# Attention's output projection: features on partitions, weight stationary, one turn per batch row

### What does this kernel compute?

```python
scores = jnp.einsum('bhid,bhjd->bhij', q, k) * scale
scores = jnp.where(causal, scores, -jnp.inf)
probs = jax.nn.softmax(scores, axis=-1)
out = jnp.einsum('bhij,bhjd->bhid', probs, v)
out = out.transpose(0, 2, 1, 3).reshape(batch, seq_len, NUM_HEADS * HEAD_DIM)
out = jnp.einsum('btd,od->bto', out, wo)
...
x = x + _L0_attn_ref(_layernorm(x, axis=-1), wq, wk, wv, wo)
```

### What was edited?

The output projection takes the weight as the stationary operand and the whole context (512 columns) as the moving one, so the result gathers with output features on partitions. Once per batch row, in stage 8, ScalarE copies the gathered bank to SBUF (`out_feat`), TensorE turns it in four 128x128 transposes into the same bank, and VectorE's sum with the residual waits for those. In stage 8 the output projection stands ahead of the V projection in TensorE's order; in the other stages it stays at the end.

```diff
--- before.py
+++ after.py
@@ -1051,6 +1051,7 @@
         probs = [sb(f"probs{a}", [P, P_COLS]) for a in range(2)]
         probs_t = [sb(f"probs_t{a}", [P, P_COLS]) for a in range(2)]
         ctx_t = sb("ctx_t", [P, S])
+        out_feat = sb("out_feat", [P, S])
         result = sb("result", [P, CH, P])
 
         score_bank = [bank(f"score{i}") for i in range(3)]
@@ -1073,6 +1074,7 @@
         inv_done, probs_ready = sem("inv_done"), sem("probs_ready")
         turned, turn_out_dve, turn_out_act = sem("turned"), sem("turn_out_dve"), sem("turn_out_act")
         mixed, ctx_out, projected = sem("mixed"), sem("ctx_out"), sem("projected")
+        out_copied, out_turned = sem("out_copied"), sem("out_turned")
         x_loaded, summed, stored = sem("x_loaded"), sem("summed"), sem("stored")
 
         block = ctx.enter_context(nc.Block())
@@ -1278,10 +1280,15 @@
                 pe.wait_ge(ctx_out, pair(b, n, 1, 1))
                 if n == 0:
                     pe.wait_ge(summed, b + 1)
+                pe.matmul(out_bank[:, :], w_o[:, n, :], ctx_t[:, :], start=(n == 0), stop=(n == PAIRS - 1),
+                          skip_group_check=True).then_inc(projected, 1)
+
+            def turn_result(b):
+
+                pe.wait_ge(out_copied, b + 1)
                 for c in range(CH):
-                    mm = pe.matmul(out_bank[:, c * P:(c + 1) * P], ctx_t[:, c * P:(c + 1) * P], w_o[:, n, :],
-                                   start=(n == 0 and c == 0), stop=(n == PAIRS - 1), skip_group_check=True)
-                mm.then_inc(projected, 1)
+                    mm = pe.transpose(out_bank[:, c * P:(c + 1) * P], out_feat[:, c * P:(c + 1) * P], ident[:, :])
+                mm.then_inc(out_turned, 1)
 
             inputs(halves[0])
             pe.wait_ge(w_ready, 8)
@@ -1315,11 +1322,15 @@
                     mix(b, n - 1)
                 if this:
                     turn(b, n, 0, (0, 1))
+                if n == PAIRS:
+                    project_out(b, n - 1)
                 if ahead:
                     project_v(nxt, pair(b, n + 1, 3, 2))
                 if this:
                     turn(b, n, 0, (2,))
-                if before:
+                if n == PAIRS:
+                    turn_result(b)
+                elif before:
                     project_out(b, n - 1)
 
             stages(pe, stage)
@@ -1394,6 +1405,9 @@
                     act.activation(ctx_t[:, :], ctx_bank[:, :], ACT.Copy).then_inc(ctx_out, 1)
                 if this:
                     turn_out(b, n, 0, 1)
+                if n == PAIRS:
+                    act.wait_ge(projected, pair(b, PAIRS, 1, 0))
+                    act.activation(out_feat[:, :], out_bank[:, :], ACT.Copy).then_inc(out_copied, 1)
                 if ahead:
                     take(v_tok[(n + 1) % 2][:, :, :], job, 2)
                 if this:
@@ -1503,7 +1517,7 @@
                 if this:
                     normalise(b, n, 1)
                 if n == PAIRS:
-                    dve.wait_ge(projected, pair(b, PAIRS, 1, 0))
+                    dve.wait_ge(out_turned, b + 1)
                     dve.wait_ge(x_loaded, b * 16 + 16)
                     dve.tensor_tensor(out=result[:, :, :], in0=out_bank[:, :].rearrange("p (c d) -> p c d", c=CH),
                                       in1=result[:, :, :], op=ALU.add).then_inc(summed, 1)
```

### What did one profiled run look like?

One profiled execution on the slowest core, in us unless ns is written; L12 is line 12 of the kernel. 1 busy time (PEld: TensorE's weight loads), 2 busy tenths in 40 slices (PEclk: granted clock), 3 DMA queues, 4 the chain that ended last, 5 costly groups with the idle time before them and its releaser, 6 DMA issues. The chain is left out here.

```text
span 4056.3 us, 75739 instructions
## 1 busy us (share of the span) xinstructions
PE 3692.9 (91%) x20775; PEld 1705.9 (42%) x20775; DVE 2987.4 (74%) x4752; ACT 2654.9 (65%) x5756; POOL 482.9 (12%) x1050
## 2 busy tenths in 40 slices
PE   4999999999999994999999997899999999999996
PEld 2333333333333332666666664333333333333332
DVE  4777777777777765888888887677777777777775
ACT  1677777777777763555555554477777777777774
POOL 0000000110101001111221221000001110100101
PEclk6899999999999997999999998699999999999997
DMA  4333333333333332111111111333333333333331
GB/s 95 61 66 68 61 64 65 66 69 66 65 65 61 68 68 80 39 45 42 45 44 42 45 44 46 63 66 63 67 65 65 65 69 67 62 68 64 65 64 51
DMA packets 209137, 247.74 MB, mean 61 GB/s; under 512 B 33611, under 2 KB 116063, under 8 KB 208991
## 3 DMA queue, kind: packets, MB, share of 16 engines
q1 hardware_dynamic: 208990, 246.07, 30.0%
HBM read 49.98 MB, written 8.27 MB: 14 GB/s over the span
## 5 line engine op out<-in xcount | busy, mean ns | idle before, releaser
L740 DVE TENSOR_REDUCE ffn_neg_max<-ffn_score 128x2 f32<-128x1024 f32 (+1 forms) x1920 | 1875.3, 1005 | 573.7 <-PE ffn_score L556 559.4
L645 ACT ACTIVATE ffn_probs<-ffn_shifted 128x512 f32<-128x512 f32 x3072 | 1717.3, 595 | 577.3 <-PE ffn_shifted L572 561.6
L572 PE MATMUL ffn_shifted<-ffn_queries,ffn_keys 50*128 50x512 f32 x3072 | 1252.1, 469 | 21.8 <-ACT ffn_probs L645 17.5
L556 PE MATMUL ffn_score<-ffn_keys,ffn_queries 48*128 48x512 f32 x3072 | 1145.2, 454 | 3.3 <-DVE ffn_neg_max L740 3.3
L556 PEld LDWEIGHTS ffn_score<-ffn_keys,ffn_queries 48*128 48x128 f32 x3072 | 471.4, 189 | 872.7 <-issue 443.2
L586 PE MATMUL ffn_mix<-ffn_probs,ffn_values 128*32 128x512 f32 x6144 | 811.0, 612 | 1.3 <-ACT ffn_probs L645 0.2
L572 PEld LDWEIGHTS ffn_shifted<-ffn_queries,ffn_keys 50*128 50x128 f32 x3072 | 506.8, 187 | 144.1 <-ACT ffn_probs L645 93.7
L1358 ACT ACTIVATE a_probs<-a_score,a_neg_max 128x128 f32<-128x128 f32 (+3 forms) x512 | 264.5, 526 | 231.4 <-DVE a_neg_max L1461 231.4
L858 POOL TENSOR_TENSOR ffn_neg_parts<-ffn_neg_max,ffn_zero 128x8 fp32r<-128x8 f32 x384 | 76.7, 200 | 2582.3 <-DVE ffn_neg_max L740 2582.3
L1239 PE MATMUL a_score<-a_k_rot,a_q_rot 128*128 128x128 f32 (+3 forms) x1024 | 346.3, 454 | 7.0 <-DVE a_k_rot L1454 6.4
L1461 DVE TENSOR_REDUCE a_neg_max<-a_score 128x1 f32<-128x128 f32 (+3 forms) x512 | 220.2, 480 | 64.6 <-PE a_score L1241 64.4
(11 more groups left out here) (141 smaller groups left out, 3725.7 us busy)
## 6 DMA issues: line engine op xcount, KB each, us to landing
ffn_keys<-ffn_k_parts SPq DMA_DIRECT2D x576, 128.0 KB, 3.8
ffn_queries<-ffn_q_parts SPq DMA_DIRECT2D x576, 128.0 KB, 3.8
a_q_swap<-a_q_raw SPq DMA_DIRECT2D x256, 64.0 KB, 2.0
a_k_swap<-a_k_raw SPq DMA_DIRECT2D x256, 64.0 KB, 2.0
ffn_w_qk<-folded_weights SPq DMA_DIRECT2D x96, 129.0 KB, 2.1
ffn_w_node<-folded_weights SPq DMA_DIRECT2D x96, 128.5 KB, 3.5
ffn_w_v<-folded_weights SPq DMA_DIRECT2D x96, 64.0 KB, 3.0
ffn_queries<-ffn_neg_rows SPq DMA_DIRECT2D x384, 8.0 KB
```

The lines of the kernel that those rows point to most:

```text
L556: mm = pe.matmul(score_bank[i], q[rows, j % 4, i * P:(i + 1) * P].bitcast(F32R), k[rows, j % 4, :].bitcast(F32R), start=True, stop=True)
L572: pe.matmul(shifted_bank[i % 2][:, :], k[rows, h % 4, i * P:(i + 1) * P].bitcast(F32R), q[rows, h % 4, :].bitcast(F32R), start=True, stop= ...
L645: act.activation(probs[g][:, h % 4, i, :], shifted_bank[i % 2][:, :], ACT.Exp).then_inc(exp_done, 1)
L740: dve.tensor_reduce(neg_max[u % 2][:, col + n:col + n + width], score_pair[p][:, n * S:(n + width) * S].rearrange("p (c k) -> p c k", c=wi ...
```

### How long did it take before?

| what | us |
|---|---|
| time, median of 3 runs (lowest, highest) | 4054.61 (4049.28, 4059.03) |
| time of the profiled execution | 4058.08 |
| its span | 4056.3 |
| busy in the span: TensorE, VectorE, ScalarE, GpSimd | 3692.9, 2987.4, 2654.9, 482.9 |
| attention stretch (1605 to 2515): span | 910.00 |
| busy in it: TensorE, VectorE, ScalarE, GpSimd | 880.55, 756.26, 525.68, 176.89 |

### What was predicted before the run?

The prediction took the attention part's 64 stages of 13.74 us as all that changes, and summed 4.5 us at row ends plus 1.2 us after the last row minus 1.5 us saved, about +4 us: 4058 us, range 4047 to 4070.

### Faster or slower?

The kernel needs nearly the same time, 0.26% more.

The changed kernel takes 4066.11 us (median of 10 runs, 4062.35 to 4068.32), the kernel before 4054.45 us beside it (10 runs, 4049.28 to 4060.79). The ratio is 1.0026, 95% interval 1.0016 to 1.0036: slower by 6.5 to 14.6 us.

The account below looks back on a forecast made before the run.

Parts of the forecast that it names:

- The likeliest case: Whole kernel: about 4058 us, a change within 0.2% of the kernel before, chance 0.68.
- a case that was given 0.22: Whole kernel: slower by over 0.2%, chance 0.22.
- The change in the sum: Whole kernel: 4.5 us at row ends plus 1.2 us after the last row minus 1.5 us saved, about +4 us.
- The delay of the query projection: At a batch row's end: the next query projection starts about 1.65 us later, behind the moved output projection.
- only 0.3 to 1.0 us of it would remain: Row ends: of the 1.65 us delay, 0.3 to 1.0 us remains, 7 times, 2 to 7 us in all.
- The idle time of VectorE ahead of its next maxima: After a row's end: VectorE idles 1.41 us before its first maxima, so part of the delay is hidden.
- TensorE's wait for the rotated keys: Stage after a row's end: scores wait 0.70 us for the rotated keys, so part of the delay is hidden.
- the tail: After the last row: nothing hides the copy and the transposes, about 1.2 us more, once.
- The copy and the transposes beside the V projection: Row ends in stage 8: ScalarE's copy and the four transposes fit beside the V projection and its copy.
- The saving: Each of 64 attention stages: shorter output projection frees 0 to 0.06 us, 0 to 4 us in all, likely 1.5 us.
- The way named for the slower end: Row ends: VectorE's late start moves with TensorE and hides nothing; 7 times 1.65 us and the tail, about 4067 us.

### Why was the prediction right in its range and too low in its sum?

The measured 4066.11 us lies in the predicted range of 4047 to 4070 us. The likeliest case, about 4058 us and no change beyond 0.2%, did not come: the kernel is slower by 0.26% (interval 0.16% to 0.36%, so not clear of 0.2%), a case that was given 0.22. The change in the sum was +4 us; measured were +11.7 us, of which 8.3 us are located.

The main cause of the outcome is the new order at the end of a batch row. The output projection has to wait for the context copy, and the V projection, which used to fill that wait, was put behind it. TensorE stands idle 1.25 us, the next query projection starts 3.37 us after the context copy in place of 1.65 us, and each row takes 111.85 us in place of 110.60. With nothing but this order changed in the kernel before, a row took 111.88 us.

- The delay of the query projection was forecast as 1.65 us and measured as 1.72 us: right.
- That only 0.3 to 1.0 us of it would remain is the term that was too small; 1.25 us per row remained. The idle time of VectorE ahead of its next maxima was read as slack that would absorb the delay. It was no slack of the path: TensorE, busy 13.87 of the 14 us around a row's end in the kernel before, had nearly no gap to take up a delay, so its delay went on by itself. With VectorE's loop jump taken out of the changed kernel the maxima came 0.9 us sooner and a row still took 111.82 us.
- TensorE's wait for the rotated keys in the stage after was counted as slack too, as if it could absorb its whole 0.70 us. It shrank by 0.42 us per row on average, because the keys moved themselves, from 16.1 to 17.1 us after the context copy. In the kernel before they waited 1.17 us for GpSimd's part. In the changed kernel GpSimd's part stood at the same place, but VectorE's copy of turned probabilities had waited for TensorE, and the rotation of the queries behind it took 1.99 us in place of 1.37. It was the same with VectorE's jump taken out, so the keys were late through TensorE and not through the jump. Why that rotation took longer wasn't tested.
- The delay was counted seven times. Six row ends lost 1.25 us each; the seventh, ahead of the last row, shows no loss beside the tail.
- The copy and the transposes beside the V projection were forecast to fit, and did. After the last row, where nothing covers them, they were forecast at 1.2 us and measured at 1.3 us.
- The saving was forecast as 0 to 4 us, likely 1.5, because the query projection also waits for the V product's copy. The rows show nothing of it: with the product turned and nothing else changed, the query projection started 0.98 us after the output projection as before, and a row took 110.58 us. The wait for the copy is real (TensorE's loading waited for it 43.9 us in 62 places in place of 5.0 us in 8), but there was little to free: where nothing else held the next product, it started 0.96 us after the turned product and 1.00 us after the four.
- The way named for the slower end, that VectorE's late start moves along and nothing is hidden, gave about 4067 us. That the time came so close is in part luck: 7 x 1.65 + 1.2 us were counted there, the two profiled executions show 6 x 1.25 + 1.3 us, and 3.4 us of the medians' difference aren't located.

What isn't settled: how much VectorE's later jump would cost in the changed kernel if TensorE were on time. Holding VectorE about 0.45 us longer than the change does, with TensorE on time, made a row 112.72 us; the same hold at the change's own length was not run. With the changed kernel's projections back in the old order, rows were up to 0.3 us longer where VectorE's maxima came later, which suggests that the slack there is nearly used up.

### What carries over to other kernels?

Before an operation is moved ahead in an engine's queue, look at what it waits for and at what filled that wait: here the piece that was pushed back, the V projection with its copy, was the one that the next stage's first product had to wait for. An idle gap on another engine counts as slack only if the delayed engine has a gap of its own on the path; follow its queue through the next stages. A gap that it does have, here the wait for the keys, absorbs its full length only if what ends it does not itself depend on the delayed engine. And fewer weight loads save time only where loading ends last, not where the products cover it or the next one waits for a copy.

### What did the runs show of the hardware?

VectorE's jump back to its loop's start is far longer than the branch. In the changed kernel the branch at the second row's end took 0.07 us by its record, and the first instruction at the loop's start came 2.97 us after the branch's start. With VectorE held until the scores were there, it then sat 3.28 us with nothing to wait for but issue; with the loop written out of the changed kernel, the maxima came 0.9 us sooner. The Trainium skill's page "Advanced Engine Details and Errata", section "Control Flow Timing", gives about 108 ns for a compare-and-branch. The branches' own records are shorter here, 0.055 to 0.072 us; the time until the next instruction came, nearly 3 us, is not in that figure.

Eight weight loads, whose records fill 0.97 us, cost almost nothing. Where the V projection follows the output projection freely, its first product started 1.00 us after the start of four products with 128 columns (the kernel before with the order alone changed) and 0.96 us after one with 512 (changed kernel): 0.04 us. The Trainium skill's page "TensorE: Matmul & The Clock Gate", section "Step-by-step: what each phase is for", says that the next weights load while the present product runs. The 0.04 us agree.
